# Two LayerNorm normalisations on ScalarE, and the output scale folded into the sign weights

**Profiler page.** How to read it: one execution, slowest core, us unless ns; L and a number is a source line. 1 busy time by engine, 2 the same in 40 slices (tenths; PEclk the granted TensorE clock), 3 DMA queues, 4 the chain that set the end, 5 groups by cost and what they waited for, 6 DMA issues and landing times.

```text
span 818.0 us, 34704 instructions
## 1 busy us (share of the span) xinstructions
PE 742.6 (91%) x15040; PEld 622.9 (76%) x15040; DVE 682.7 (83%) x2197; ACT 423.0 (52%) x946; POOL 345.8 (42%) x356
## 2 busy tenths in 40 slices
PE   4899999999989998999989999899989999999973
PEld 3777887878877787877778778777878777778752
DVE  6676699897989889797987989988798888979746
ACT  2366654545565554566445466445546655455610
POOL 6221235353635435353552634445262444526241
PEclk9699999999999999999999999999999999999985
DMA  4000000010000000000000000000000000000000
GB/s 159 3 28 3 2 4 3 3 29 3 28 3 3 28 4 28 3 2 29 27 4 3 29 3 28 4 2 28 3 29 3 2 28 2 29 3 16 2 15 26
DMA packets 19479, 13.34 MB, mean 16 GB/s; under 512 B 768, under 2 KB 18560, under 8 KB 19328
## 3 DMA queue, kind: packets, MB, share of 16 engines
q1 hardware_dynamic: 17600, 9.54, 3.8%
q10 hardware_dynamic: 1728, 1.59, 0.6%
HBM read 6.93 MB, written 4.19 MB: 14 GB/s over the span
## 4 chain that ended last, share of the span: by engine, by line
PE 58%; DVE 28%; issue 7%; ACT 4%; POOL 2%; DMA 1%; DVEq 0%; ACTq 0%; POOLq 0%
PE R L415 13%; PE F L457 12%; DVE Z L673 8%; PE RET L446 4%; PE F L295 4%; ACT z_h L535 3%; DVE st L651 3%; DVE kx L791 3%; PE RET L437 3%; PE F L303 3%; PE R L299 3%; DVE S L825 3%; PE F L296 3%; PE F L299 3%; PE R L303 2%
## 5 line engine op out<-in xcount | busy, mean ns | idle before, releaser
L1001 POOL TENSOR_TENSOR rs<-vv,power 128x4 f32<-128x4 f32 (+1 forms) x144 | 124.9, 892 | 403.7 <-DVE vv L679 338.7
L415 PEld LDWEIGHTS R<-q_in,kx 32*128 32x128 f32 x4096 | 126.7, 191 | 37.7 <-issue 31.9
L586 ACT COPY vx<-vt 32x128 f32<-32x128 f32 x512 | 150.6, 294 | 8.6 <-DVE hbias L724 3.0
L535 ACT ACTIVATE z_h<-F 128x512 fp32r<-128x512 f32 x64 | 38.0, 594 | 215.8 <-PE F L303 215.8
L415 PE MATMUL R<-q_in,kx 32*128 32x64 f32 (+1 forms) x4096 | 136.7, 276 | 10.6 <-DVE half_state L807 8.6
L825 DVE TENSOR_TENSOR S<-R,con 128x768 f32<-128x768 f32 x128 | 116.5, 951 | 30.4 <-PE R L415 29.5
L457 PE MATMUL F<-w,hid 128*128 128x128 f32 x1024 | 122.8, 278 | 0.8 <-ACT hid L601 0.8
L457 PEld LDWEIGHTS F<-w,hid 128*128 128x128 f32 x1024 | 116.7, 192 | 2.7 <-ACT hid L601 1.5
L601 ACT ACTIVATE hid<-F,f1bias 128x512 f32<-128x512 f32 x128 | 84.6, 686 | 51.2 <-PE F L299 50.9
L997 POOL TENSOR_TENSOR X<-X,row 128x512 f32<-128x512 f32 x64 | 82.2, 1284 | 23.9 <-DVE Z L673 23.9
L303 PE MATMUL F<-con,Z 128*128 128x128 f32 x320 | 51.5, 284 | 27.4 <-DVE Z L673 26.6
(11 more groups left out here) (110 smaller groups left out, 1382.5 us busy)
## 6 DMA issues: line engine op xcount, KB each, us to landing
xin<-x_dram SPq DMA_DIRECT2D x16, 256.0 KB, 3.3
out_dram<-OUT SPq DMA_DIRECT2D x16, 256.0 KB, 2.4
w<-ffn_w_dram ACTq DMA_DIRECT2D x2, 512.0 KB, 7.1
wp<-proj_w_dram ACTq DMA_DIRECT2D x1, 512.0 KB, 4.8
row<-rows_dram SPq DMA_DIRECT2D x1, 512.0 KB, 9.0
con<-consts_dram SPq DMA_DIRECT2D x1, 418.0 KB, 5.2
wo_in<-reto_w_dram SPq DMA_DIRECT2D x1, 128.0 KB, 6.1
ws_in<-sign_w_dram SPq DMA_DIRECT2D x1, 64.0 KB, 6.5
```

Source lines behind the costliest of these rows:

```text
L415: mm = nc.tensor.matmul(R[g][:, at:at + w], kx[quad(g), t * CHUNKS + c, :, :], q_in[quad(g), t, c * CHUNK:c * CHUNK + w], start=True, stop ...
L586: ins = nc.scalar.copy(vx[j * CHUNK:(j + 1) * CHUNK, :, c, :, j * DH:(j + 1) * DH], v[:, :, :, j, :])
L1001: nc.gpsimd.tensor_tensor(dst, src, power[:, 0:dst.shape[1]], ALU.pow).then_inc(done, 1)
```

**Starting point.**

- median of 3 runs: 818.81 us (815.22 to 819.49)
- profiled execution: 819.8 us, span 818.0 us
- TensorE (PE) busy: 742.6 us, 91%
- VectorE (DVE) busy: 682.7 us, 83%
- ScalarE (ACT) busy: 423.0 us, 52%
- GpSimd (POOL) busy: 345.8 us, 42%
- chain that ended last: PE 58%, DVE 28%, issue 7%, ACT 4%, POOL 2%

**Computes.**

```python
def block(x):                                   # x: (8, 1024, 128), the normalised input
    for i in range(2):
        p = layer_norm(x, ln1_g[i], ln1_b[i]) @ proj_w[i] + proj_b[i]
        q, k, v, xo = split(p, 4)               # q, k, v: 16 heads of 8
        scores = einsum("bhld,bhmd->bhlm", q, k) * decay[None]   # causal, gamma_h ** (l - m)
        ret = merge_heads(einsum("bhlm,bhmd->bhld", scores, v))
        x = x + (ret * silu(xo)) @ reto_w[i] + reto_b[i]
        h = layer_norm(x, ln2_g[i], ln2_b[i])
        x = x + gelu(h @ ffn1_w[i] + ffn1_b[i]) @ ffn2_w[i] + ffn2_b[i]
    return layer_norm(x, lnf_g, lnf_b)

x = x + block(_layernorm(x))
w = (weights >= 0) * 2.0 - 1.0                  # (128, 128)
y = einsum("bsi,oi->bso", _layernorm(x), w) * scale + bias
out = x + clip(y, -100, 100)
```

**Change tried.** ScalarE takes over two normalisations from VectorE: it computes x*rs + (-mean*rs) with one activation for each 128x128 tile. For this VectorE writes the negated mean, and GpSimd multiplies it by the inverse root after each root. The normalisation of the first norm (Z1) stands on ScalarE after the values are spread, and that of the input tile (X) stands between the second and the third GELU. The sign weights are multiplied by the output scale once at the start; in each ending the VectorE multiplication of the product by the scale becomes the addition of the bias row, and GpSimd's bias addition goes.

```diff
@@ ScalarE
+            def scaled(dst, src, part):
+                for t in range(TILES):
+                    ins = nc.scalar.activation(dst[:, t, :], src[:, t, :], IDENTITY,
+                                               bias=nm1[:, part, t:t + 1], scale=rs1[:, part, t:t + 1])
+                return ins
+
+            def first_normalise(r):
+                act.wait_ge(nm1_ok, r.count(1, 1))
+                if r.past():
+                    act.wait_ge(z1_t, r.count(1, 0))
+                scaled(Z1, X[r.stream] if r.layer else xin[r.stream], 0).then_inc(z1_ok, 1)
+
+            def input_normalise(r):
+                if r.layer == 0:
+                    act.wait_ge(nm0_ok, r.group(1, 1))
+                    scaled(X[r.stream], xin[r.stream], X0_PART).then_inc(x0_ok, 1)
...
                 if has_f:
-                    for n in range(HC):
-                        gelu(n)
+                    gelu(0)
+                    gelu(1)
+                if has_r:
+                    input_normalise(r)
+                if has_f:
+                    gelu(2)
+                    gelu(3)
...
                     for c in range(CHUNKS):
                         spread_values(c)
                     if not r.final:
+                        first_normalise(r.after(1))
                         z1_high(r.after(1))
                         projection(r.after(1), 0)
@@ VectorE
+            def opposite(dst, mv):
+                nc.vector.tensor_scalar(dst[:, :], mv[:, :, 0], -1.0, None, ALU.mult)
...
                     statistics(X[st], st1, mv1, ln1, lambda k: r.count(4, k))
+                    opposite(minus1, mv1)
                     shifted(vv1[:, 0, :], mv1).then_inc(ln1, 1)
-
-            def first_normalise(r):
-                dve.wait_ge(rs1_ok, r.count(1, 1))
-                if r.past():
-                    dve.wait_ge(z1_t, r.count(1, 0))
-                src = X[r.stream] if r.layer else xin[r.stream]
-                normalise(Z1, src, mv1, rs1[:, 0, :]).then_inc(z1_ok, 1)
-
-            def input_normalise(r):
-
-                if r.layer == 0:
-                    dve.wait_ge(rs0_ok, r.group(1, 1))
-                    normalise(X[r.stream], xin[r.stream], mv1, rs1[:, X0_PART, :]).then_inc(x0_ok, 1)
...
-                def scale_last():
+                def last_bias():
                     dve.wait_ge(signed, tail.group(1, 1))
-
-                    nc.vector.tensor_tensor(YS[:, :, :], by_tile(F[1][:, :]), over_tiles(row[:, ROW_SC, :]),
-                                            ALU.mult).then_inc(ys_ok, 1)
+                    if tail.past_groups():
+                        dve.wait_ge(yc_ok, tail.group(1, 0))
+                    nc.vector.tensor_tensor(YB[:, :, :], by_tile(F[1][:, :]), over_tiles(row[:, ROW_BI, :]),
+                                            ALU.add).then_inc(yb_ok, 1)
...
-                if has_r:
-                    input_normalise(r)
...
                     mask(2)
                     mask(3)
-                    if not r.final:
-                        first_normalise(r.after(1))
                     apply_gates()
...
-            nc.vector.tensor_scalar(ws[:, :], ws_ge[:, :], -1.0, None, ALU.add).then_inc(prep, 1)
+            nc.vector.tensor_scalar(ws_pm[:, :], ws_ge[:, :], -1.0, None, ALU.add).then_inc(prep, 1)
+            dve.wait_ge(prep, 6)
+            nc.vector.tensor_tensor(ws[:, :], ws_pm[:, :], row[:, ROW_SC, :], ALU.mult).then_inc(prep, 1)
@@ GpSimd
+            def shift(part, ready, value, done):
+                pool.wait_ge(ready, value)
+                nc.gpsimd.tensor_tensor(nm1[:, part, :], minus1[:, :], rs1[:, part, :], ALU.mult).then_inc(done, 1)
+
             def first_root(r):
+                if r.past():
+                    pool.wait_ge(z1_ok, r.count(1, 0))
                 inverse_root(rs1[:, 0, :], vv1[:, 0, :], ln1, r.count(4, 4), rs1_ok)
+                shift(0, rs1_ok, r.count(1, 1), nm1_ok)
                 if r.layer == 0:
+                    if r.past_groups():
+                        pool.wait_ge(x0_ok, r.group(1, 0))
                     inverse_root(rs1[:, X0_PART, :], vv1[:, X0_PART, :], ln1, r.count(4, 4), rs0_ok)
+                    shift(X0_PART, rs0_ok, r.group(1, 1), nm0_ok)
...
                 def output():
-                    pool.wait_ge(ys_ok, tail.group(1, 1))
-                    add_row(YB, YS, ROW_BI).then_inc(yb_ok, 1)
                     pool.wait_ge(yb_ok, tail.group(1, 1))
```

More of the change, by code:

```diff
@@ L131, in retention_ffn @@
         ws_ge = sb("ws_ge", [P, WIDTH])
+        ws_pm = sb("ws_pm", [P, WIDTH])
         ws = sb("ws", [P, WIDTH])
@@ L146, in retention_ffn @@
         X0_PART = 1
-        vv1, rs1 = sb("vv1", [P, 2, TILES]), sb("rs1", [P, 2, TILES])
+        vv1, rs1, nm1 = (sb(n, [P, 2, TILES]) for n in ("vv1", "rs1", "nm1"))
+        minus1 = sb("minus1", [P, TILES])
         vv2, vv3, vv4, rs2, rs3, rs4 = (sb(n, [P, TILES]) for n in ("vv2", "vv3", "vv4", "rs2", "rs3", "rs4"))
@@ L152, in retention_ffn @@
         z4_t = sb("z4_t", [P, GROUP])
-        Y3, YG, YS, YB, YC = (sb(n, [P, TILES, WIDTH]) for n in ("Y3", "YG", "YS", "YB", "YC"))
+        Y3, YG, YB, YC = (sb(n, [P, TILES, WIDTH]) for n in ("Y3", "YG", "YB", "YC"))
         U3 = [sb(f"U3{s}", [P, TILES, WIDTH]) for s in range(STREAMS)]
@@ L184, in retention_ffn @@
         prep_pool = sem("prep_pool")
-        rs0_ok = sem("rs0_ok")
+        rs0_ok, nm0_ok, nm1_ok = sem("rs0_ok"), sem("nm0_ok"), sem("nm1_ok")
         rs1_ok, rs2_ok, rs3_ok, rs4_ok = (sem(f"rs{n}_ok") for n in range(1, 5))
@@ L201, in retention_ffn @@
             sem(n) for n in ("ln3", "y3_ok", "yg_ok", "u3_ok", "ln4", "z4_ok", "z4_tt", "z4_tok"))
-        signed, ys_ok, yb_ok, yc_ok, out_ok, xrb_ok = (
-            sem(n) for n in ("signed", "ys_ok", "yb_ok", "yc_ok", "out_ok", "xrb_ok"))
+        signed, yb_ok, yc_ok, out_ok, xrb_ok = (
+            sem(n) for n in ("signed", "yb_ok", "yc_ok", "out_ok", "xrb_ok"))
         ident = con[:, C_ID:C_ID + P]
@@ L207, in retention_ffn @@
         PARAMS_IN = 16 * 5
-        PREP_W, PREP_B, PREP_ALL = 1, 3, 10
+        PREP_W, PREP_B, PREP_ALL = 1, 3, 11
         PREP_POOL = 2 * 3
@@ L357, in ffn1 @@
                             if tail is not None:
-                                pe.wait_ge(ys_ok, tail.group(1, 1))
+                                pe.wait_ge(yb_ok, tail.group(1, 1))
                         if n >= 2:
@@ L391, in z4_transposes @@
                     if not has_f:
-                        pe.wait_ge(ys_ok, tail.group(1, 0))
+                        pe.wait_ge(yb_ok, tail.group(1, 0))
                     transposes(F[1], Z4).then_inc(z4_tt, 1)
@@ L638, in _ @@
             act.dma_start(w2[:, :, :, :], ffn2_w.rearrange("l (c p) n -> p l c n", p=P)).then_inc(params, 16)
+            first_normalise(Turn(0, 0))
             z1_high(Turn(0, 0))
@@ L679, in shifted @@
                 return nc.vector.tensor_scalar(dst, mv[:, :, 1], EPS, None, ALU.add)
+            def opposite(dst, mv):
+                nc.vector.tensor_scalar(dst[:, :], mv[:, :, 0], -1.0, None, ALU.mult)
             def first_norm(r):
                 st = r.stream
+                if r.past():
+                    dve.wait_ge(nm1_ok, r.count(1, 0))
                 if r.layer == 0:
+                    if r.past_groups():
+                        dve.wait_ge(nm0_ok, r.group(1, 0))
                     dve.wait_ge(x_in[st], r.step(16, 16))
                     statistics(xin[st], st1, mv1, ln1, lambda k: r.count(4, k))
+                    opposite(minus1, mv1)
                     shifted(vv1[:, X0_PART, :], mv1)
@@ L882, in output @@
                 def output():
-                    dve.wait_ge(ys_ok, tail.group(1, 1))
-                    add_row(YB, YS, ROW_BI).then_inc(yb_ok, 1)
                     dve.wait_ge(yb_ok, tail.group(1, 1))
@@ L901, in play @@
                     if tail is not None:
-                        scale_last()
+                        last_bias()
                     if lst is not None:
@@ L961, in _ @@
             first_norm(Turn(0, 0))
-            first_normalise(Turn(0, 0))
             def split_weights(w, gain, w_g, w_h, w_l, before):
```

**Outcome.** Run time went down by 2.9%.

The changed kernel takes 795.4 us, median of 4 runs (793.13 to 796.42), against 819.15 us (815.22 to 822.42) of the kernel before: a ratio of 0.9708, 95% interval 0.9659 to 0.9757, so 23.8 us or 2.9% faster. The profiled execution has a span of 792.6 us (before 818.0) and a mean granted clock of 0.982 (before 0.974).

A forecast was written before the change was run, and what follows sets the result against it. The prediction took TensorE (91% busy) to bound the kernel, idling mostly at play ends for Z1. It summed -20.8 + 3 + 3 - 4, about -19 us, to 800 us, range 793 to 809.

The forecast's parts named there:

- two costs: GpSimd's X bias addition pushed back in eight plays, 3 us; third GELU delayed by the input normalisation in some 8 plays, 3 us.
- the term for Z1: TensorE's transposes wait for Z1 at the end of a play; about 20.8 us in 20 cases, all of it should go.
- the one for half_state: Part of TensorE's 8.6 us of waits for half_state goes with GpSimd's bias addition in the endings: 4 us gained.
- Z1's place behind the masks on VectorE: VectorE writes Z1 only after mask(3), so TensorE's transposes wait, 1.83 us in the play shown.
- off the path: The input normalisation on VectorE was held not to be on the path; the sum gave its removal no gain.
- ScalarE's price: Four ScalarE instructions for Z1 estimated at 1.2 to 1.3 us, from 0.29 us for a 32x128 copy.
- GpSimd's bias addition coming too late for VectorE's residual addition: GpSimd's two added products push its X bias addition behind the earlier output projection in eight plays, about 0.4 us each, 3 us.
- the input normalisation delaying the third GELU: On ScalarE, the input normalisation delays the third GELU by up to 0.4 us in some 8 plays, 3 us.
- The strongest way to the slower side: A 128x128 activation costs 0.7 us, Z1 comes 1.5 us later, third GELU 2 us later in 16 plays: about 835 us.

**Why the prediction came out right, and where its steps were wrong.**

The forecast was 800 us in a range of 793 to 809, and 795.4 was measured. The direction and the main place were right. The sum was -20.8 us for Z1, 3 us each for two costs, and -4 us for half_state, about -19. The measured waits are -13.8 us for Z1 and -8.4 us for half_state, one of the costs did not show, and the other is not settled. That 800 came within 5 us of 795.4 is in part luck: the term for Z1 was 7 us too large, the one for half_state 4.4 us too small and the costs were up to 6 us too large, and these errors offset each other. In the mechanism, the prediction named Z1's place behind the masks on VectorE as what makes it late. It saw that the four instructions took 3.02 us beside GpSimd's additions, but gave that no part in the sum. With the additions held back and the place kept, TensorE had no steady wait for Z1 left.

**The main cause.** The changed kernel is faster because TensorE no longer waits for VectorE at two points, Z1 and half_state, where VectorE's instructions ran stretched beside GpSimd's additions. Those two waits were 13.8 and 8.6 us of the steady part, 22.4 us in all, and 0.2 us of them is left; that part (from the second turn's Z1, near 40 us, to the closing plays) became 19.9 us shorter, of 25.4 us between the two profiled spans. What shows the cause is the kernel in which no work left VectorE: GpSimd only stood still while VectorE wrote Z1, and the kernel took 801.7 us against 819.7. With the scale folded into the sign weights as well it took 797.6 us, 20.7 us faster than before, with both normalisations still on VectorE; the whole change is 23.8 us faster. The change itself takes Z1 out of VectorE's queue and away from GpSimd's additions in one step; these two kernels show that lifting the stretch alone gives nearly all of it. Taking work off VectorE shortens the same wait too, as the input normalisation below shows. The single instructions of one Z1, in the timeline of the kernel before, beside what GpSimd did:

```profile
416.33 0.33 DVE L673 TENSOR_SCALAR Z<-xin,mv,rs 128x128 f32<-128x128 f32 x1
...
416.72 1.32 POOL L997 TENSOR_TENSOR XRB<-xin,row 128x512 f32<-128x512 f32 x1
...
416.84 1.29 DVE L673 TENSOR_SCALAR Z<-xin,mv,rs 128x128 f32<-128x128 f32 x1
...
418.01 1.26 POOL L997 TENSOR_TENSOR X<-X,row 128x512 f32<-128x512 f32 x1
...
418.05 1.30 DVE L673 TENSOR_SCALAR Z<-xin,mv,rs 128x128 f32<-128x128 f32 x1
```

An instruction that takes 0.33 us alone begins 0.12 us after a GpSimd addition has begun and ends at 418.13, 0.09 us after that addition; the next one meets the next addition and ends 0.08 us after it. They are not slowed by a share, they end just after GpSimd's instruction ends. The Trainium skill says this of the same two engines (SBUF — State Buffer, "Who interferes with whom"): the port pair that they share is an exclusive lock, and whoever comes second is blocked for the other's whole instruction, a `tensor_scalar` in its two-port mode and a `tensor_tensor` with two SBUF inputs on VectorE included. For GpSimd's 128x512 additions the rows agree: a mask, which reads one input from PSUM, took 0.95 us with one beside it for 0.68 us, as without, and the decayed queries (qd), two SBUF inputs, took 0.67 us alone and 1.56 us beside GpSimd's output addition. For its inverse roots (128x4, 1.0 us each) they do not: the first two instructions of this Z1 ran beside the second root, until 416.76, in 0.33 us each, and kx takes at most 0.49 us beside a root as without one. So not every GpSimd instruction blocks for its whole length. Which mode the normalisations ran in no row shows.

**The wait for Z1 was over-counted.** The prediction took 20 of the 21 waits on the line (20.8 of 26.6 us) as the steady price of Z1, near 1 us each, and put the longest, 5.8 us, at the start. The wait at the start is 3.9 us, and the 5.8 us one comes at 803 us, near the end. The list of waits is by line, and one line serves Z1, Z2 (the feed-forward's normalised input) and Z4 (that of the sign product). Cut at 780 us, the same list has 13.8 us in 15 waits. The other 9.0 us, the 5.8 with them, lie in the last plays, where Z2 and Z4 are awaited on the same line, and the changed kernel still has them (9.0 us in 5 waits). The steady waits are not spread evenly either: 10.6 of the 13.8 us fall in the seven plays that make Z1 for stream 1, layer 0. Z1 moved to ScalarE alone gave 17.4 us, of which 13.8 us are in the steady part (742.0 to 728.2).

**half_state was under-counted.** The prediction gave 4 us for the part of the 8.6 us that would go with GpSimd's bias addition. 8.4 us went, and the scale folded into the sign weights, alone, gave 11.0 us (808.7 us), since kx, the instruction ahead of half_state, takes 0.78 us instead of 1.28 and VectorE reaches Z1 earlier as well.

**The input normalisation was called off the path, and it was on it.** Moved to ScalarE alone it gave 11.4 us (808.3 us; 8.3 us in the steady part), a part of it because GpSimd's added product put its additions later against Z1, which took 2.07 us instead of 3.02. The chain that ended last, followed in the kernel before through the play that makes Z1 for stream 1, layer 0 (26.1 us long; start, us, what):

```profile
402.63 1.30 DVE kx L791
403.93 0.20 DVE half_state L807
404.13 0.97 DVE qd L774
405.10 1.69 DVE gate L799
406.79 1.03 DVE X L673 x4
407.81 0.78 DVE st L651 x4
...
410.78 1.10 DVE Y L673 x4
...
411.90 0.69 DVE XO L767
412.60 0.78 DVE st L651 x4
...
414.68 1.73 DVE S L825 x2
416.40 0.35 DVE Z L673 x2
...
416.84 2.52 DVE Z L673 x2
...
419.41 0.66 PE F L303 x4
```

From kx to the transposes the chain runs through VectorE with gaps of under 1 us, and the input normalisation (X, 1.03 us) is a link of it. No wait of TensorE names it; only the chain does. But it is no gain of its own: with Z1 on ScalarE and the scale folded, the kernel took 792.3 us with the input normalisation left on VectorE, against 795.4 with it moved. Z1 alone, the fold alone and the input normalisation alone gave 17.4, 11.0 and 11.4 us, 39.8 us in sum, and together 23.8. Z1 and the fold nearly add up (28.4 us in sum, 26.0 together); it is the input normalisation that adds nothing. It shortens the same run of VectorE up to Z1, and once Z1 is off VectorE that run holds nobody: the shortest of these 26.1 us plays lasts 23.7 us with it moved and without.

**ScalarE's price was too low, without harm.** The prediction put one 128x128 activation at 0.3 us, from a 32x128 copy. It takes 0.48 us, and four take 1.65:

```profile
L541 ACT ACTIVATE Z<-xin,nm,rs x64: 477/479/496, 8.8 to 686.7; 128x128 f32<-128x128 f32 x64
L541 ACT ACTIVATE X<-xin,nm,rs x64: 482/487/492, 20.4 to 699.2; 128x128 f32<-128x128 f32 x64
```

(minimum, median and maximum in ns over the span). The Trainium skill (ScalarE: Activation LUTs, "What ACT_TABLE_LOAD costs") prices it: it gives 186 ns and 0.833 ns per element, and about 93 ns for each pointer operand, which for 128 elements with scale and bias from memory is an estimate of 479 ns; the trace's median for Z1 is 479. ScalarE had been waiting 2.8 us for GpSimd's product ahead of the Z1 at 405.47 us, and Z1 still came 0.3 us before the transposes, so 0.4 us more cost nothing.

**Of the two costs set against it, 3 us each, one did not show and one is open.** The first was GpSimd's bias addition coming too late for VectorE's residual addition. In the changed kernel's trace VectorE has no wait for GpSimd's bias addition at all. In the play shown its residual addition began at 409.44, right behind the low part of Z1, although the bias addition came last in GpSimd's row. The second was the input normalisation delaying the third GELU. TensorE's steady waits for a GELU were 0.4 us before and 1.1 us after, but the kernel with the input normalisation back on VectorE is 3.1 us faster (792.3 against 795.4), just what the prediction put. The intervals overlap, so this is not settled.

The strongest way to the slower side asked for 0.7 us an activation and 1.5 us of delay for Z1. The price came out between the two, at 0.48, and four activations took 1.65 us where VectorE had needed up to 3.02.

**What to carry to other kernels.**

When an instruction's mean is well over its median (Z1 of layer 0 here: 0.70 us on average, 0.34 at the median, 3.4 at most), look at what GpSimd runs beside it before moving work to another engine: a wait that keeps GpSimd still until Z1 is written, 1.7 us in the play shown, gave 18.0 us where the whole change gave 23.8. A small instruction added on one engine can shift a collision on another, so a gain is read from the timeline before it is put down to the work that moved. A list of waits by line has to be cut by stretch where a helper serves several tiles, and whether an operation is on the path is read from the chain, not from who waits for it. Gains of single moves that shorten the same run don't add up: here 39.8 us of parts gave 23.8. And a sum that comes near the measured time is checked term by term, for its errors may have offset each other.

**What the runs showed of the hardware.**

- A 128x128 normalisation on VectorE takes 0.34 us alone and 1.29 us when it begins just behind a 128x512 GpSimd addition of 1.3 us; it ends 0.08 to 0.09 us after that addition.
- Four of them took 1.1 us alone, and 1.5, 2.1, 2.5 or 3.0 us by how much of one or two GpSimd instructions they met.
- An instruction of 512 elements ended later behind GpSimd's: kx 0.28 to 0.29 us after it, gate 0.54 us (405.02 to 406.78, GpSimd's output addition to 406.24).
- GpSimd's inverse roots (128x4, 1.0 us) stretched neither kx (0.49 us beside one) nor the first two instructions of Z1 (0.33 us each).
- The longest one, 3.40 us at the start of the kernel before, ran from 9.24 to 12.64 us beside four memsets of GpSimd in a row (9.36 to 12.56) and ended 0.08 us after the last. Behind two additions in a row (416.72 and 418.01) an instruction ended after the first. Why the memsets held it longer is open.
- The granted clock of TensorE was 0.50, the lower of its two levels (1.2 GHz), between 420.4 and 423.8 us in the kernel before (0.66 on average from 419 to 424), behind a wait for Z1 of 1.83 us; the same wait in other plays had no such fall (1.00 between 322 and 327 us), and the changed kernel and all six others show 1.00 between 40 and 740 us. The play concerned took 23.96 us where the others of its kind took 22.16 to 22.99. One case is not a rule.
